# A 42-row tail of the hidden layer, with its high and low parts side by side in one chunk of 106 rows

## The chip, the cores and the metric

The kernel runs on one core of one Trainium2 chip. The metric is the device time of one execution in microseconds. Three runs of the kernel before took 2273.22 us in the median (2272.82 to 2274.33).

## The reference, cut to what matters

The program is a stack of blocks on x of shape (8, 512, 256): a gated cross attention, a mixture of experts, a second attention, and then two identical layers of local attention with a gated feed-forward part. Only the end of these two layers is touched by the change:

```python
DIM = 256; DEPTH = 2; HEADS = 8; DIM_HEAD = 64
HID = int(DIM * 4 * 2 / 3)                 # 682
def _layer(x, wqkv, qs, ksc, wo, lg, lb, w1, b1, w2, b2):
    ...                                    # attention over windows of 128; o is (b, n, 512)
    x = x + o @ wo
    h = shift_token(x)
    h = (h - mu) / jnp.sqrt(var + 1e-05) * lg + lb
    h = h @ w1 + b1                        # (b, n, 2 * 682)
    a, g = jnp.split(h, 2, axis=-1)
    h = a * jax.nn.gelu(g, approximate=False)
    x = x + h @ w2 + b2                    # w2 is (682, 256)
    return x
for l in range(DEPTH):
    x = _layer(x, ...)
```

Inputs, weights and output are float32.

## The kernel before, in words

All work of the layers is in `layer_phase`. A loop over the 2 layers holds a loop over 4 pairs of batch entries, so there are 8 **turns**, and each turn works on two **streams** (s = 0, 1), one batch entry of 512 rows each. Each engine has its own program; semaphores (`Sig`) and a ring of 8 PSUM banks (`Ring`, `ring.take`, `ring.moved`) set the order. TensorE's order in a turn is written out by hand: the q, k, v products, the attention units with the products by wo of stream 0 among them, then the feed-forward part. That last part is `times_w1(0, ..)` with `times_wo(1)` between its pieces, `times_w2(0, 0)`, `times_w1(1, ..)`, `times_w2(0, 1)`, the 16 transposes of the next input (`turn_y`, L1886), `times_w2(1, 0)` and `times_w2(1, 1)`.

A product with float32 accuracy is made of three products of the rounded type fp32r. Weights and data are split into a high part (rounded to fp32r) and a low part (what is left), and `split_matmul` issues high by high (L124), high by low (L125) and low by high (L126). Each is one matmul instruction with its own weight load.

The 682 hidden values lie on partitions in MH = 6 chunks m: five of 128 rows and a last one of TAIL = 42 rows. `HH[s]` holds the high parts; it shares memory with `QKT[s]`, the turned queries and keys of the attention, so that what lies in it is overwritten every turn. `hidden(s, m, True)` names the place of the low part; for m = 5 it is in a tile of the attention's scores or probabilities. The chain for one chunk is: TensorE writes bank a (and g); ScalarE applies Gelu (L1858, `GL`); VectorE multiplies (`hidden_whole`, L1716); ScalarE rounds (`hidden_high`, L1845); VectorE subtracts (`hidden_low`, L1709). `times_w2(s, g)` waits for all six low parts of its stream, and for each of two blocks i of 128 rows runs over m: 6 chunks of three products with 256 columns, the last chunk with 42 rows. These are 4 groups and 8 tail chunks in a turn.

The matrix w2 is split once for each layer by GpSimd ahead of the loop over pairs (L1505 rounds to `W2[0]`, L1508 subtracts to `W2[1]`, two instructions each, the second of each for the tail of 42 rows). `W2[2]` is the unsplit matrix in the memory of `W2[1]`. In a turn GpSimd adds the two parts of the rotated heads and scales the keys (L1515, L1520), multiplies the probabilities by their shares (L1534, L1537), computes 1/std of the layer norm (`rstd_of`, L1523, L1525) and, for each stream after wo has been added, adds b2 (L1543). VectorE's `normalize(s)` is 4 times the pair L1651 (reads `Y`, in SBUF) and L1652 (reads a PSUM bank). VectorE's add of w2's result to the sum is `new_y` (L1726), and that of the output is L1731; the ScalarE queue stores both.

## Time and profile before

| | |
|---|---|
| median of 3 runs | 2273.22 us (2272.82 to 2274.33) |
| the profiled execution's own time | 2276.31 us |
| its span, first to last instruction | 2274.6 us |
| mean granted TensorE clock | 0.863 of full speed |
| TensorE matmul busy | 1764.1 us (78%), 10664 instructions |
| VectorE busy | 1416.5 us (62%) |
| ScalarE busy | 852.8 us (37%) |
| GpSimd busy | 763.8 us (34%) |

PE is TensorE, DVE is VectorE, ACT is ScalarE, POOL is GpSimd. In a timeline the first number is the start in us from the start of the span, the second how long the instructions lasted, then come engine, line, operation, the tiles written and read, sizes, and how many instructions are merged (x). A matmul's size is given as weight rows by weight columns, then data rows by data columns. Matmuls are pipelined, so what one costs in a row of them is the distance from its start to the next start, not its duration. In square brackets stands how long the engine was idle before, and what ended that.

### The profile page before, as it was taken

The numbers are of one execution on the slowest core, as the hardware profiler recorded it, in microseconds if no ns is written. First come the engines' busy times: TensorE is split into PE (matmuls) and PEld (weight loads), VectorE is DVE, ScalarE is ACT, GpSimd is POOL, SyncE is SP. The second block draws the span as 40 slices with busy tenths as digits, with TensorE's granted clock in tenths as the row PEclk, the third lists the DMA queues.
The fourth block names the chain that finished last, engine by engine and source line by source line (L and its number), as shares of the span: only waits on it lengthen the run. The fifth ranks groups of instructions, "written<-read, shape, count | busy, mean of one in ns | idle before, by whom it ended". The sixth has DMA issues, their size and how long they took to land.

```text
span 2274.6 us, 36822 instructions
## 1 busy us (share of the span) xinstructions
PE 1764.1 (78%) x10664; PEld 1420.8 (62%) x10664; DVE 1416.5 (62%) x4185; ACT 852.8 (37%) x2211; POOL 763.8 (34%) x671
## 2 busy tenths in 40 slices
PE   6678763225647588898899898897889889889888
PEld 6656553214425466686686676676678667667667
DVE  2468876764116687567558558657756755865864
ACT  2223211001201057337337337424733733733742
POOL 1023322302752265136116207305513512620630
PEclk8588875555878789999899999998999989999999
DMA  6265414102534420010010010030001001001001
GB/s 222 77 185 149 131 54 131 38 0 68 109 49 150 161 91 20 20 39 20 19 39 20 10 48 20 10 109 28 20 20 39 20 20 39 20 11 47 20 11 47
DMA packets 128835, 132.37 MB, mean 58 GB/s; under 512 B 34188, under 2 KB 118880, under 8 KB 127616
## 3 DMA queue, kind: packets, MB, share of 16 engines
q1 hardware_dynamic: 86400, 79.39, 11.6%
q10 hardware_dynamic: 36096, 42.08, 5.3%
q0 software_dynamic: 6144, 8.52, 2.3%
q8 instruction: 95, 1.56, 0.3%
q14 instruction: 100, 0.82, 0.1%
HBM read 82.56 MB, written 47.42 MB: 57 GB/s over the span
## 4 chain that ended last, share of the span: by engine, by line
PE 46%; DVE 9%; issue 5%; ACT 4%; DMA 0%; ACTq 0%; DVEq 0%; POOL 0%; POOLq 0%; SPq 0%; PEldq 0%
PE layer_bank L124 11%; PE layer_bank L125 10%; PE layer_bank L126 10%; PE layer_bank L2005 4%; PE layer_bank L1992 4%; PE layer_bank L1978 4%; ACT layer_scores L1829 2%; PE layer_bank L1902 2%; DVE layer_o L1651 1%; DVE layer_o L1652 1%; PE layer_bank L1920 1%; DVE layer_probsT_r L1709 1%; PE layer_bank L1886 1%; DVE layer_ss L1613 1%; DVE layer_scores L1581 1%
## 5 line engine op out<-in xcount | busy, mean ns | idle before, releaser
L1515 POOL TENSOR_TENSOR layer_along_t<-layer_along_t,layer_scores 128x1024 f32<-128x1024 f32 x64 | 174.1, 2720 | 369.2 <-DVE layer_scores L1582 363.9
L1829 ACT ACTIVATE layer_scores<-layer_scores,layer_nmax 128x256 f32<-128x256 f32 (+1 forms) x512 | 240.0, 474 | 64.2 <-DVE layer_nmax L1678 64.2
L1678 DVE CUSTOM_DVE_ANT_0 layer_scores<-layer_bank,layer_mask 128x256 f32<-128x256 f32 (+1 forms) x512 | 169.8, 387 | 50.4 <-PE layer_bank L1978 45.1
L124 PE MATMUL layer_bank<-layer_wqkv_high,layer_hT 128*128 128x512 f32 x384 | 159.4, 415 | 32.4 <-DVE layer_wqkv_low_r L1567 24.2
L1992 PE MATMUL layer_bank<-keep_ident,layer_scores 128*128 128x128 f32 x896 | 133.2, 289 | 53.0 <-DVE layer_o L1652 24.6
L1858 ACT ACTIVATE layer_scores<-layer_bank,layer_b_g 128x512 f32<-128x512 f32 x96 | 66.0, 687 | 262.0 <-PE layer_bank L126 262.0
L1992 PEld LDWEIGHTS layer_bank<-keep_ident,layer_scores 128*128 128x128 f32 x896 | 99.4, 145 | 96.2 <-issue 35.4
L125 PE MATMUL layer_bank<-layer_wqkv_low_r,layer_hT 128*128 128x512 f32 x384 | 154.1, 401 | 0.0
L126 PE MATMUL layer_bank<-layer_wqkv_high,layer_oT 128*128 128x512 f32 x384 | 153.9, 401 | 0.0
L124 PE MATMUL layer_bank<-layer_hT,layer_w_high 128*128 128x512 f32 (+1 forms) x352 | 140.5, 399 | 15.5 <-DVE layer_oT L1666 15.5
L1534 POOL TENSOR_TENSOR layer_scores<-layer_scores,layer_rden 128x256 f32<-128x256 f32 (+1 forms) x128 | 103.1, 826 | 134.4 <-DVE layer_rden L1625 134.4
L1978 PE MATMUL layer_bank<-layer_qkT 64*128 64x256 f32 (+1 forms) x1024 | 138.8, 392 | 11.2 <-DVE layer_scores L1582 6.1
L124 PE MATMUL layer_bank<-layer_w_high,layer_qkT_r 128*128 128x256 f32 (+1 forms) x384 | 128.0, 333 | 17.7 <-DVE layer_probsT_r L1709 17.7
L125 PE MATMUL layer_bank<-layer_oT,layer_w_high 128*128 128x512 f32 (+1 forms) x352 | 139.7, 397 | 0.0
L126 PE MATMUL layer_bank<-layer_hT,layer_w_low_r 128*128 128x512 f32 (+1 forms) x352 | 139.2, 396 | 0.0
L1537 POOL TENSOR_TENSOR layer_scores<-layer_scores,layer_rden 128x1024 f32<-128x1024 f32 x64 | 121.2, 1893 | 38.0 <-DVE layer_rden L1625 38.0
L2005 PE MATMUL layer_bank<-layer_probsT,layer_v 128*64 128x128 f32 (+1 forms) x1280 | 131.4, 340 | 0.0
L596 PE MATMUL mlstm_bank<-mlstm_xT,mlstm_cT 128*128 128x512 f32 (+3 forms) x256 | 101.7, 520 | 37.3 <-DVE mlstm_weights L538 20.4
L1811 ACT ACTIVATE layer_scores<-layer_bank 128x512 f32<-128x512 f32 x128 | 75.2, 600 | 143.8 <-PE layer_bank L126 111.5
L1580 DVE TENSOR_TENSOR layer_along_t<-layer_bank,layer_along 128x512 f32<-128x512 f32 x128 | 84.8, 663 | 59.0 <-ACT layer_scores L1811 37.4
L125 PE MATMUL layer_bank<-layer_w_low_r,layer_qkT_r 128*128 128x256 f32 (+1 forms) x384 | 114.7, 299 | 0.0
L608 PEld LDWEIGHTS mlstm_bank<-mlstm_v,mlstm_weights 128*128 128x128 f32 x640 | 92.7, 215 | 29.2 <-DVE mlstm_weights L538 15.6
(300 smaller groups left out, 4569.7 us busy)
## 6 DMA issues: line engine op xcount, KB each, us to landing
layer_y<-y SPq DMA_DIRECT2D x18, 512.0 KB, 3.8
mlstm_m<-running_max SPq DMA_DIRECT2D x8, 1024.0 KB, 9.3
layer_along_t<-x SPq DMA_DIRECT2D x16, 512.0 KB, 4.4
y<-layer_o ACTq DMA_DIRECT2D x16, 512.0 KB, 3.6
out<-layer_along_t ACTq DMA_DIRECT2D x16, 512.0 KB, 4.0
expert_rows<-router_row ACTq DMA_DIRECT2D x8, 528.0 KB, 4.6
nrm_ctx<-ctx SPq DMA_DIRECT2D x8, 512.0 KB, 7.7
nrm_x<-x SPq DMA_DIRECT2D x8, 512.0 KB, 7.8
```

The lines of the kernel that those rows point to most:

```text
L124: nc.tensor.matmul(out, wh, dh, start=start, stop=False)
L125: nc.tensor.matmul(out, wh, dl, start=False, stop=False)
L126: return nc.tensor.matmul(out, wl, dh, start=False, stop=stop)
L596: mm = nc.tensor.matmul(scores["qk", k, g][:, at:at + n], CT[s][:, kd, j * P:(j + 1) * P], XT[s][:, kd, h % 2, j * P:S], start=True, stop= ...
L1515: nc.gpsimd.tensor_tensor(T1[i][:], T1[i][:], T2[i], ALU.add).then_inc(*roped.up())
L1534: ins = nc.gpsimd.tensor_tensor(x, x, share.broadcast_to([P, 2, (i + 1) * P]), ALU.mult)
L1537: ins = nc.gpsimd.tensor_tensor(x, x, rden[u % RB][:].unsqueeze(2).broadcast_to([P, NT, 2 * P]), ALU.mult)
L1678: ins = nc.vector.tensor_tensor_reduce(SM[k % RB][:, c, own, :], psum[:, own, :], mask[:, own, :], -1.0, 3.0e38, ALU.add, ALU.min, nmax[k ...
L1829: ins = nc.scalar.activation(x, x, ACT.Exp, bias=nmax[k % RB][:, c:c + 1], scale=-1.0, accum_out=den[k % RB][:, c:c + 1])
L1978: mm = nc.tensor.matmul(banks[b][:, (i * 2 + a) * P:(i * 2 + 2) * P], QKT[s][part, pair, w * P:(w + 1) * P], QKT[s][part, PAIRS_H + pair, ...
L1992: mm = nc.tensor.transpose(bank[:, (2 * i + a) * P:(2 * i + a + 1) * P], SM[u % RB][:, 2 * b + i, a, :], K.ident[:])
L2005: mm = nc.tensor.matmul(bank[b * LD:(b + 1) * LD, first * P:last * P], V[s][:, j, 2 * pair + b, :], part, start=(n == 0), stop=(n == len(b ...
```

## The change

The tail chunk of each stream gets one place of 106 rows (WIDE = 64 + 42) in `HH[s]`: the high part at rows 0 to 41, the low part at rows 64 to 105, rows between them zero. `W2[0]` gets the high part of w2's tail at rows 0 to 41 and once more at rows 64 to 105; `W2[1]` gets the low part at rows 0 to 41 and zeros below. Two products of 106 rows then give high by high plus low by high, and high by low. The rows that have to be zero are cleared by GpSimd: in `W2` once at the start of the phase, in `HH[s]` once for each turn and stream, ahead of L1543. ScalarE waits for that (`cleared`) before it rounds a tail chunk. GpSimd copies the tail's high part of w2 to rows 64 to 105 once for each layer, after a wait for its own two roundings. SyncE waits for the clearing of `W2` before it loads w2.

```diff
@@ hidden
+            if low and m == MH - 1:
+                return HH[s][P // 2:, m, :]
@@ semaphores
-        ... (("weights_high", 3), ("weights_split", 3), ("w2_split", 4)))
+        ... (("weights_high", 3), ("weights_split", 3), ("w2_split", 5)))
+        cleared = Sig(R.sem("rest_cleared"), STREAMS)
@@ sync, ahead of the load of w2
+                    sp.wait_ge(mset, 5)
@@ gpsimd, once
-                for x in (mask, shift, carry):
-                    nc.gpsimd.memset(x[:], 0.0).then_inc(mset, 1)
-                pool.wait_ge(mset, 3)
+                for x in (mask[:], shift[:], carry[:], plain(W2[0][:, MH - 1, :]), plain(W2[1][:, MH - 1, :])):
+                    nc.gpsimd.memset(x, 0.0).then_inc(mset, 1)
+                pool.wait_ge(mset, 5)
@@ gpsimd, once for each layer, between the roundings and the subtractions
+                    hold(pool, K.pool_passed, *w2_split.now(l))
+                    nc.gpsimd.tensor_copy(W2[0][P // 2:WIDE, MH - 1, :], W2[2][0:TAIL, MH - 1, :]).then_inc(*w2_split.up())
@@ gpsimd, in each turn, for s in two
-                            pool.wait_ge(*ring.moved(t, ("wo", s, NT // 2 - 1)))
+                            hold(pool, K.pool_passed, *ring.moved(t, ("wo", s, NT // 2 - 1)))
+                            nc.gpsimd.memset(plain(HH[s][:, MH - 1, :]), 0.0).then_inc(*cleared.up())
                             nc.gpsimd.tensor_tensor(O[s][:, :, D:2 * D], Y[s][:], b2[:]..., ALU.add).then_inc(*yb2.up())
@@ scalar, hidden_high
+                            if m == MH - 1:
+                                act.wait_ge(*cleared.at(t, s + 1))
@@ tensor, times_w2
-                                for m in range(MH):
-                                    r = P if m < MH - 1 else TAIL
-                                    mm = split_matmul(nc, bank[:, i % 2 * D:(i % 2 + 1) * D],
-                                                      (HH[s][0:r, m, i * P:(i + 1) * P], hidden(s, m, True)[0:r, i * P:(i + 1) * P]),
-                                                      [x[0:r, m, :] for x in W2[0:2]], start=(m == 0), stop=(m == MH - 1))
+                                out, block = bank[:, i % 2 * D:(i % 2 + 1) * D], slice(i * P, (i + 1) * P)
+                                for m in range(MH - 1):
+                                    split_matmul(nc, out, (HH[s][:, m, block], hidden(s, m, True)[:, block]),
+                                                 [x[:, m, :] for x in W2[0:2]], start=(m == 0), stop=False)
+                                nc.tensor.matmul(out, HH[s][0:WIDE, MH - 1, block], W2[0][0:WIDE, MH - 1, :], start=False, stop=False)
+                                mm = nc.tensor.matmul(out, HH[s][0:WIDE, MH - 1, block], W2[1][0:WIDE, MH - 1, :], start=False, stop=True)
```

`hold` is a wait followed by an increment of a counter on the same engine. TensorE's wait ahead of `times_w2(0, 0)` counts 5 in place of 4.

## Rows read from the trace of the kernel before

**Rows 1.** The page's chain of work that ended last, by line.
```profile
PE layer_bank L124 11%; PE layer_bank L125 10%; PE layer_bank L126 10%; PE layer_bank L2005 4%; PE layer_bank L1992 4%; PE layer_bank L1978 4%; ACT layer_scores L1829 2%; PE layer_bank L1902 2%; DVE layer_o L1651 1%; DVE layer_o L1652 1%; PE layer_bank L1920 1%; DVE layer_probsT_r L1709 1%; PE layer_bank L1886 1%; DVE layer_ss L1613 1%; DVE layer_scores L1581 1%
```

**Rows 2.** Groups by line and shape, TensorE: line, shapes, count, busy us, mean ns.
```profile
L124 PE MATMUL layer_bank<-layer_w_high,layer_qkT_r 42*128 42x256 f32 x64 | 26.5, 414 | 0.0
```

**Rows 3.** Timeline of TensorE around one tail chunk, last turn, times_w2(1, 0).
```profile
2260.39 0.28 PE L126 MATMUL layer_bank<-layer_w_high,layer_scores_r 128*128 128x256 f32 x1
2260.60 0.38 PE L124 MATMUL layer_bank<-layer_w_high,layer_qkT_r 42*128 42x256 f32 x1
2260.82 0.28 PE L125 MATMUL layer_bank<-layer_w_low_r,layer_qkT_r 42*128 42x256 f32 x1
2260.94 0.28 PE L126 MATMUL layer_bank<-layer_w_high,layer_scores_r 42*128 42x256 f32 x1
2261.15 0.39 PE L124 MATMUL layer_bank<-layer_w_high,layer_qkT_r 128*128 128x256 f32 x1
2261.37 0.28 PE L125 MATMUL layer_bank<-layer_w_low_r,layer_qkT_r 128*128 128x256 f32 x1
2261.49 0.28 PE L126 MATMUL layer_bank<-layer_w_high,layer_qkT_r 128*128 128x256 f32 x1
```

**Rows 4.** The same around a tail chunk of times_w2(0, 0), last turn.
```profile
2230.94 0.41 PE L126 MATMUL layer_bank<-layer_w_high,layer_probsT_r 128*128 128x256 f32 x1
...
2231.66 0.41 PE L125 MATMUL layer_bank<-layer_w_low_r,layer_qkT_r 42*128 42x256 f32 x1
2231.88 0.41 PE L126 MATMUL layer_bank<-layer_w_high,layer_probsT_r 42*128 42x256 f32 x1
...
2232.60 0.41 PE L125 MATMUL layer_bank<-layer_w_low_r,layer_qkT_r 128*128 128x256 f32 x1
```

**Rows 5.** Waits of TensorE: who, for whom, us in total, times, mean us.
```profile
PE layer_bank L1992 <- DVE layer_o L1652: 24.6, 8, 3.1
...
PE layer_bank L124 <- DVE layer_probsT_r L1709: 17.7, 8, 2.2
```

**Rows 6.** Timelines of VectorE and TensorE, last turn, around times_w2(1, 0).
```profile
2253.66 1.46 DVE L1709 TENSOR_TENSOR layer_scores_r<-layer_scores,layer_qkT_r 128x512 fp32r<-128x512 f32 x2
...
2258.66 0.36 PE L124 MATMUL layer_bank<-layer_w_high,layer_qkT_r 128*128 128x256 f32 x1
```

**Rows 7.** The chain in order of time, where two turns meet.
```profile
2090.03 3.75 issue
```

**Rows 8.** Timeline of GpSimd, last turn.
```profile
2190.23 2.36 POOL L1543 TENSOR_TENSOR layer_o<-layer_y,layer_b 128x1024 f32<-128x1024 f32 x1
2212.26 2.40 POOL L1543 TENSOR_TENSOR layer_o<-layer_y,layer_b 128x1024 f32<-128x1024 f32 x1 [19.67 <-DVE layer_y L1632]
2218.29 0.23 POOL L1523 TENSOR_SCALAR layer_vare<-layer_stats 128x4 f32<-128x4 f32 x1 [3.63 <-DVE layer_stats L1646]
```

**Rows 9.** Timeline of VectorE, last turn, in normalize(0).
```profile
2188.52 1.83 DVE L1651 TENSOR_SCALAR layer_o<-layer_y,layer_stats,layer_rstd 128x128 f32<-128x128 f32 x1
...
2190.60 2.07 DVE L1651 TENSOR_SCALAR layer_o<-layer_y,layer_stats,layer_rstd 128x128 f32<-128x128 f32 x1
...
2192.92 0.33 DVE L1651 TENSOR_SCALAR layer_o<-layer_y,layer_stats,layer_rstd 128x128 f32<-128x128 f32 x1
```

**Rows 10.** Groups by line and shape, GpSimd: count, busy us, mean ns.
```profile
L692 POOL MEMSET router_zero<- 128x1056 f32 x1 | 1.0, 977 | 6.2 <-POOLq L2050 6.2
L1505 POOL CAST layer_w_high<-layer_w_low 42x256 fp32r<-42x256 f32 x2 | 0.8, 390 | 0.0
...
L1478 POOL MEMSET layer_mask<- 128x256 f32 x1 | 0.3, 311 | 0.0
```

**Rows 11.** Timelines of GpSimd and VectorE at the start of layer 0.
```profile
820.08 2.40 POOL L1515 TENSOR_TENSOR layer_along_t<-layer_along_t,layer_scores 128x1024 f32<-128x1024 f32 x1
...
820.14 2.37 DVE L1589 TENSOR_SCALAR layer_norm<-layer_norm 128x16 f32<-128x16 f32 x1
```

**Rows 12.** Timeline of GpSimd at the start of layer 1.
```profile
1555.28 2.41 POOL L1515 TENSOR_TENSOR layer_along_t<-layer_along_t,layer_scores 128x1024 f32<-128x1024 f32 x1 [12.43 <-DVE layer_scores L1582]
```

More of the change, by code:

```diff
@@ L1392, in layer_phase @@
         weights = (("wqkv", Wqkv), ("wo", Wo), ("w1", W1))
-        w_high, w_split, w2_split = (Sig(R.sem(n), c) for n, c in (("weights_high", 3), ("weights_split", 3), ("w2_split", 4)))
+        w_high, w_split, w2_split = (Sig(R.sem(n), c) for n, c in (("weights_high", 3), ("weights_split", 3), ("w2_split", 5)))
         tabs = Sig(R.sem("scaled_tables"), 4)
@@ L1541, in _ @@
                         for s in two:
-                            pool.wait_ge(*ring.moved(t, ("wo", s, NT // 2 - 1)))
+                            hold(pool, K.pool_passed, *ring.moved(t, ("wo", s, NT // 2 - 1)))
+                            nc.gpsimd.memset(plain(HH[s][:, MH - 1, :]), 0.0).then_inc(*cleared.up())
                             nc.gpsimd.tensor_tensor(O[s][:, :, D:2 * D], Y[s][:], b2[:].unsqueeze(1).broadcast_to([P, NT, D]), ALU.add).then_inc(*yb2.up())
                         rstd_of(1)
-                        for x in (pstep, k_ready, roped, shares, yb2, rs):
+                        for x in (cleared, pstep, k_ready, roped, shares, yb2, rs):
                             x.close()
@@ L2021, in _ @@
                         turn_normed(1)
-                        pe.wait_ge(*w2_split.at(l, 4))
+                        pe.wait_ge(*w2_split.at(l, 5))
                         times_w2(0, 0)
```

## The prediction, on record before the changed kernel ran

> **What bounds the kernel now.** I read four views. The page's chain of work that ended last comes first: L124, L125 and L126, the three products of `split_matmul`, lead it with 11, 10 and 10% [rows 1]. So TensorE's own issue of split products is the longest thing on the path, and an instruction taken out of it counts. Second, the groups by shape: 64 matmuls on L124 have 42 rows, which is 8 tail chunks in each of 8 turns, 3 products each [rows 2]. Third, the timeline of TensorE inside `times_w2`, for the distances between starts. Fourth, TensorE's waits and the timelines of its neighbours, to see whether time saved in `times_w2` reaches the end.
>
> **A tail chunk now, full clock.** The reader is to see in [rows 3] that products of 128 rows start 0.12 us apart (2261.37 to 2261.49), and that this pace breaks at both borders of the tail chunk. The five distances from the last 128-row product before the chunk to the second one after it are 0.21, 0.22, 0.12, 0.21 and 0.22, in sum 0.98 us. Five ordinary ones would be 0.59 (at 0.118, the mean over many of them, 0.12 in the rows). So the chunk pays 0.39 us, about 0.10 at each of four places, for going from 128 rows to 42 and back, more than three times what one of its products costs.
>
> **The same at half clock.** In [rows 4] an ordinary distance is 0.22 (2231.66 to 2231.88; 0.213 in the mean): the granted clock is at 1.2 GHz, its lower level, after TensorE waited 2.2 us for L1709 ahead of `times_w2(0, 0)` [rows 5]. There the five distances make 1.66 us.
>
> **What goes.** With 106 rows in both products I take it that the borders cost nothing, so that five distances become four ordinary ones: 0.47 in place of 0.98, a saving of 0.51 us for a chunk. From below, if the borders keep their price, only one ordinary distance goes, 0.12. I take the upper end because what changes at these borders in the rows is the number of rows and nothing else: type, columns and length of the data are the same on both sides.
> The Trainium skill ("TensorEngine Tiling (Array Packing)", Available Configurations and Key Properties) lists splits of the array at 128, 64 and 32 rows and says that changing the mode drains TensorE. By that rule 42 rows may run as 64 and 106 rows need all 128, so that the switch goes; read strictly on the row counts alone (106 is not 128) it would stay and the saving would be the lower one. The breaks in [rows 3] agree with a drain; no row here has between 65 and 127 rows of weights.
>
> **Turn by turn.** Six of the eight chunks have split products on both sides: 6 x 0.51 = 3.06. The chunk ahead of the transposes of `turn_y` keeps some change of kind at its end: between 0.31 and 0.51, taken as 0.40. The last chunk of the turn has nothing behind it; VectorE's `new_y` waits for its end, so entry (0.10 + 0.10) and the product (0.12, and rounding down) count: 0.31. That is 3.77 us for a turn, 30.2 for eight.
> At half clock a chunk saves 1.66 - 4 x 0.213 = 0.81, which is 0.30 more. It concerns `times_w2(0, 0)` alone; over the turns it holds from neither to both of its two chunks, in all about half, 8 x 0.30 = 2.4. But if the slow stretch ends by time and not by work, the freed time is filled with w1's products at the same half clock and the extra is nothing. Between 0 and 2.4 I take 1.1.
>
> **Does it reach the end?** Ahead of `times_w2(0, 0)` TensorE waits for stream 0's low parts; the chain behind that wait is not changed, so the 2.2 us stay and all that follows moves earlier by the two chunks. `times_w2(0, 1)` and the transposes then cover the chain of stream 1: its last low part ends at 2253.66 + 1.46 = 2255.12, and `times_w2(1, 0)` starts at 2258.66 [rows 6], 3.5 us of cover against the 0.9 us that w2(0, 1) loses. What comes behind the turn is a chain from `new_y` through L1731, ScalarE's store and 3.75 us of issue to the first squares of the next turn [rows 7]; it starts from the last product of w2(1, 1) and moves with it.
>
> **The clearing in each turn.** A memset of 128x512 on GpSimd is not in the trace. Between 128x256 (311 ns) and 128x1056 (977 ns) [rows 10] a straight line gives 0.52 us. For stream 1 it lies ahead of L1543 at 2212.26, which ends 3.6 us before `rstd_of(1)` is due [rows 8]: hidden, and beyond that cover it would push normalize(1) one for one. ScalarE's new wait on `cleared` finds it long done (stream 0 some 35 us, stream 1 some 40 us ahead); behind that wait on ScalarE only the next chunk's Gelu is queued.
> For stream 0 it is not hidden. L1651 lasts 0.33 us alone, but 1.83 and 2.07 while GpSimd runs L1537 and L1543 [rows 9]: the second starts at 2190.60 and ends at 2192.67, just after L1543 does (2190.23 + 2.36 = 2192.59) [rows 8]. TensorE waits 3.1 us in each turn for the L1652 behind it [rows 5], so this is on the path. With the memset first, GpSimd is free again at about 2190.8. Then the second L1651, which has been waiting, slips in between memset and L1543, as the first did between L1537 and L1543; L1543 ends about 0.75 later and now it is the third L1651 that waits for it. After it only a pair and a half of VectorE's work is left in place of two and a half (0.58 a pair). Net about +0.2 us. If the second doesn't slip in, all of the 0.52 and the longer wait count: +0.6. If the memset were no obstacle at all: 0. I take 0.2, 1.6 us over 8 turns (0 to 4.8).
> The Trainium skill ("SBUF — State Buffer", Who interferes with whom) says that a GpSimd instruction and a VectorE `tensor_scalar` in a two-port mode exclude each other for the whole instruction. [Rows 9] agree with that for L1537 and L1543; for a memset no row here shows it.
>
> **Once.** At the start of layer 0 GpSimd goes from w2's split straight to L1515 (820.08, no idle time) and VectorE's L1589 is held 2.37 us by it [rows 11]; the new copy costs what L1505's tail does, 0.39 [rows 10], and a wait of 0.1: +0.5 us, on the path (0 to 0.8). At layer 1 GpSimd idles 12.4 us before L1515 [rows 12]: hidden. The two memsets of W2 at the start (0.3 each) delay the masks, for which TensorE and VectorE wait behind the input's DMA: nothing, 0.6 at most. SyncE's new wait is met long before.
>
> **Sum.** 30.2 + 1.1 - 1.6 - 0.5 = 29.2 us off the profiled execution's 2276.3 gives 2247.1. That execution is 3.1 above the median of the runs, so the runs should show 2244.0. Its own range: all bounds for it 2276.3 - 3.1 - 32.6 = 2240.6, all against it 2273.2 - 30.2 + 4.8 + 0.8 + 0.6 = 2249.2, and where the slow stretches of the clock fall may shift by some us either way: 2237 to 2252.
>
> **Rivals.** (A) *106 rows count as another kind too*, and the borders keep their price. Against: above. Then 64 x 0.12 = 7.7 and at half clock some 0.8 more, less 2.1: 6.4 off, 2266.8. Chance 0.07.
> (B) *One border stays*, entry or exit, for instance since two products with the same weights follow each other in a new way. 0.31 in place of 0.51 for a chunk: 64 x 0.31 = 19.8, less 2.1: 2255.5. Chance 0.05.
> (C) *Slower: the half-clock stretch behind the wait for L1709 grows into `times_w1(1, ..)`.* For: it follows a wait of TensorE that stays, and its length differs from turn to turn, from nothing to the whole of `times_w2(0, 0)`, so it is not tied to the work. Against: TensorE's stream gets denser. A stretch costs half its length where TensorE bounds; to eat the 29.2 us it must grow by 7.3 us in each turn, and by 10 us it would cost 40: 2273.2 - 29.2 + 40 = 2284. Chance 0.04.
> (D) *It doesn't reach the end*: the 3.75 us of issue between turns [rows 7] end at a moment that something older sets, and swallow the 3.6 us that a turn gains. For: nothing in the chain explains their length. Against: they begin only behind L1731 and the store, which wait for the last product of the turn. 2273. Chance 0.04.
>
> **Chances.** The forecast 0.80, A 0.07, B 0.05, C 0.04, D 0.04. A measurement of this kernel tells 0.2%, 4.5 us, from no change. Faster: forecast, A and B, 0.92. Same: D, 0.04. Slower: C, 0.04. The range 2237 to 2255 reaches to B's 2255.5, half of whose chance it takes in, and leaves out A, C and D, 0.15, and a little of the forecast's own tails: under 0.2 in all.
>
> **What would show it.** In the timeline of the changed kernel the two products of 106 rows start 0.12 apart from each other and from their neighbours; if gaps of 0.2 stand at the chunk, A or B holds. TensorE's wait for L1709 stays at 2.2 us in the mean, that for L1652 goes from 3.1 to 3.3. One L1651 of the four in normalize(0) lasts about 2 us and stands third, not second. The clock's row tells C, the issue between turns D. The forecast is wrong if the whole is above 2255 or if TensorE's new products are as far apart as the old.

## The result and the profile after

The changed kernel takes 2238.25 us in the median of five runs (2230.84 to 2243.16), against 2273.22 us before (2271.84 to 2274.33). The ratio is 0.9845, with a 95% interval of 0.9825 to 0.9865: 35 us less. The forecast was 2244.0 us, and its range 2237 to 2255. The profiled execution of the changed kernel took 2243.16 us with a span of 2241.4 us; before, these were 2276.31 and 2274.6. So the two traces differ by 33.2 us, and that is the sum which the parts below have to make up.

Lines of the code have moved: L1651/L1652 are now L1658/L1659, L1709 is L1716 and L1716 is L1723, L1537 is L1543, L1543 is L1550 (the memset ahead of it is L1549), L1845 is L1854, L1515 is L1521, L1508 is L1514, L1567 is L1574, L1589 is L1596, L1992 is L2002. The two products of 106 rows are L1961 and L1962.

The page of the changed kernel has this chain by line, which answers [rows 1]:

```profile
PE layer_bank L124 10%; PE layer_bank L125 10%; PE layer_bank L126 10%; PE layer_bank L2002 4%; PE layer_bank L2015 4%; PE layer_bank L1988 3%; ACT layer_scores L1836 3%; PE layer_bank L1911 2%; DVE layer_o L1658 1%; DVE layer_o L1659 1%; PE layer_bank L1929 1%; PE layer_bank L1895 1%; PE layer_bank L1939 1%; DVE layer_probsT L1723 1%; DVE layer_ss L1620 1%
```

From the groups by shape, the first row takes the place of [rows 2], and the second shows the memset that [rows 10] only bounded:

```profile
L1961 PE MATMUL layer_bank<-layer_w_high,layer_qkT_r 106*128 106x256 f32 x64 | 19.1, 298 | 0.0
L1549 POOL MEMSET layer_qkT_r<- 128x512 f32 x16 | 8.4, 526 | 152.9 <-DVE layer_y L1639 152.9
```

TensorE's waits answer [rows 5] (us in total, times, mean):

```profile
PE layer_bank L2002 <- DVE layer_o L1659: 24.9, 8, 3.1
PE layer_bank L124 <- DVE layer_qkT_r L1716: 18.3, 8, 2.3
```

The reader is to see that the kernel is bound as before: the split products still lead the chain. Of the two waits of TensorE that the prediction watched, the one for L1659 is unchanged in mean (3.1 us); the one for L1716 is 18.3 us in all where it was 17.7, and the part on the prediction comes back to these 0.6 us. The timeline of TensorE around one tail chunk of the changed kernel, last turn, `times_w2(1, 0)`, answers [rows 3]:

```profile
2229.00 0.28 PE L126 MATMUL layer_bank<-layer_w_high,layer_scores_r 128*128 128x256 f32 x1
2229.11 0.29 PE L1961 MATMUL layer_bank<-layer_w_high,layer_qkT_r 106*128 106x256 f32 x1
2229.24 0.29 PE L1962 MATMUL layer_bank<-layer_w_low_r,layer_qkT_r 106*128 106x256 f32 x1
2229.36 0.28 PE L124 MATMUL layer_bank<-layer_w_high,layer_qkT_r 128*128 128x256 f32 x1
2229.48 0.28 PE L125 MATMUL layer_bank<-layer_w_low_r,layer_qkT_r 128*128 128x256 f32 x1
```

No start in these rows is 0.2 us from the one before it. From the last 128-row product ahead of the chunk (2229.00) to the second one behind it (2229.48) pass 0.48 us in four distances, where [rows 3] had 0.98 us in five.

Where the 33.2 us lie can be read by stage. The first table of windows is of the kernel before, the second of the changed one, both of the same turn (the second of layer 1): `times_w2(0, 0)`, `times_w1(1, ..)`, `times_w2(0, 1)`, and both groups of stream 1. The columns are the window and its length, then the busy time with the number of instructions of TensorE's matmuls, its weight loads, VectorE, ScalarE and GpSimd, then the granted clock, and the DMA's share and rate in GB/s.

```profile
1867.03:1875.02 7.99, 7.99 (x37) 7.19 (x37) 2.68 (x4) 1.27 (x2) 0.00 (x0) 0.57 0.02 7
1875.02:1890.67 15.65, 15.65 (x68) 12.47 (x68) 6.61 (x10) 5.51 (x9) 0.00 (x0) 1.00 0.01 2
1890.67:1895.60 4.93, 4.93 (x38) 4.40 (x36) 2.25 (x4) 1.95 (x3) 0.00 (x0) 1.00 0.00 0
1897.32:1907.14 9.82, 9.82 (x74) 8.88 (x73) 3.48 (x6) 1.04 (x3) 0.00 (x0) 1.00 0.33 110
```

```profile
1847.83:1853.48 5.65, 5.65 (x35) 5.65 (x35) 2.80 (x4) 1.27 (x2) 0.00 (x0) 0.70 0.01 4
1853.48:1869.02 15.54, 15.54 (x69) 12.35 (x67) 6.61 (x10) 5.52 (x9) 0.00 (x0) 1.00 0.01 2
1869.02:1873.07 4.05, 4.05 (x36) 4.05 (x35) 2.26 (x4) 1.95 (x3) 0.00 (x0) 1.00 0.00 0
1874.73:1882.73 8.00, 8.00 (x70) 8.00 (x69) 3.63 (x6) 1.05 (x3) 0.00 (x0) 1.00 0.40 135
```

Two things are to be seen. At full clock (1.00) the group of `times_w2(0, 1)` goes from 4.93 to 4.05 us and the pair of stream 1 from 9.82 to 8.06 (the stage's end is taken at the start of its last product, 8.06 in seven turns of eight and 8.00 in this one). And the first group, in which part of the time runs at half clock (1.2 in place of 2.4 GHz), loses more: its mean granted clock was 0.57 and is 0.70, and it is 2.34 us shorter, though the same two chunks were changed in it.

Taken from the starts in the timelines (the first squares are ScalarE's, all else is TensorE's) and summed over the eight turns, in us:

```
stage                                      before    after   difference
start of the span to the first q product   808.67   806.38     -2.3
end of a turn to the first squares          63.20    63.52     +0.3
first squares to the first scores          288.31   291.32     +3.0
scores to the first product by w1          588.66   588.89     +0.2
times_w1(0) with times_wo(1)               207.90   208.59     +0.7
times_w2(0, 0)                              56.47    42.15    -14.3
times_w1(1)                                123.49   124.31     +0.8
times_w2(0, 1)                              39.44    32.41     -7.0
turn_y                                      13.76    13.33     -0.4
times_w2(1, 0) and times_w2(1, 1)           78.58    64.42    -14.2
```

The groups of `times_w2`, with `turn_y`, give 35.9 us. The first of them takes 5.02 us before and 4.12 after in a turn in which all of it runs at full clock; by that, the half clock cost it 56.47 - 8 x 5.02 = 16.3 us over eight turns before and 42.15 - 8 x 4.12 = 9.2 after. So 28.8 us are borders and products, and 7.1 are clock. What lies before the layers gives 2.3, which the change can't have made: the work there is the same, and in the executions of the kernels below it takes 799 to 811 us. The rest of the layers loses 5.0 us.

### The profile page after: what moved, and what is told of

Same layout as the page of the kernel before. It is cut to its first block, busy times and chain, and to the rows that moved or that the text cites. A ratio compares the mean times of both kernels' runs of the same rounds, so it can differ in the third digit from the quotient of the medians.

```text
span 2241.4 us, 36736 instructions
## 1 busy us (share of the span) xinstructions
PE 1731.0 (77%) x10600; PEld 1403.1 (63%) x10600; DVE 1417.1 (63%) x4185; ACT 854.6 (38%) x2211; POOL 774.5 (35%) x691
## 4 chain that ended last, share of the span: by engine, by line
PE 46%; DVE 9%; issue 4%; ACT 4%; DMA 0%; DVEq 0%; ACTq 0%; POOL 0%; POOLq 0%; SPq 0%; PEldq 0%
PE layer_bank L124 10%; PE layer_bank L125 10%; PE layer_bank L126 10%; PE layer_bank L2002 4%; PE layer_bank L2015 4%; PE layer_bank L1988 3%; ACT layer_scores L1836 3%; PE layer_bank L1911 2%; DVE layer_o L1658 1%; DVE layer_o L1659 1%; PE layer_bank L1929 1%; PE layer_bank L1895 1%; PE layer_bank L1939 1%; DVE layer_probsT L1723 1%; DVE layer_ss L1620 1%
## 5 line engine op out<-in xcount | busy, mean ns | idle before, releaser
L1521 POOL TENSOR_TENSOR layer_along_t<-layer_along_t,layer_scores 128x1024 f32<-128x1024 f32 x64 | 174.0, 2718 | 346.3 <-DVE layer_scores L1589 341.2
L2002 PE MATMUL layer_bank<-keep_ident,layer_scores 128*128 128x128 f32 x896 | 132.3, 288 | 52.3 <-DVE layer_o L1659 24.9
L2002 PEld LDWEIGHTS layer_bank<-keep_ident,layer_scores 128*128 128x128 f32 x896 | 99.1, 144 | 95.1 <-issue 35.7
L1543 POOL TENSOR_TENSOR layer_scores<-layer_scores,layer_rden 128x1024 f32<-128x1024 f32 x64 | 121.3, 1895 | 38.0 <-DVE layer_rden L1632 38.0
L124 PE MATMUL layer_bank<-layer_w_high,layer_qkT_r 128*128 128x256 f32 x320 | 95.6, 299 | 18.3 <-DVE layer_qkT_r L1716 18.3
L482 ACT ACTIVATE mlstm_decay<-mlstm_m,first_a_columns 128x512 f32<-128x512 f32 (+3 forms) x128 | 59.8, 548 | 128.9 <-DMA mlstm_m<-running_max 71.7
```

Of the source, the lines that this page charges most:

```text
L124: nc.tensor.matmul(out, wh, dh, start=start, stop=False)
L1521: nc.gpsimd.tensor_tensor(T1[i][:], T1[i][:], T2[i], ALU.add).then_inc(*roped.up())
L1543: ins = nc.gpsimd.tensor_tensor(x, x, rden[u % RB][:].unsqueeze(2).broadcast_to([P, NT, 2 * P]), ALU.mult)
L2002: mm = nc.tensor.transpose(bank[:, (2 * i + a) * P:(2 * i + a + 1) * P], SM[u % RB][:, 2 * b + i, a, :], K.ident[:])
```

## The experiments

My theory T: a product whose weights have 42 rows is of another kind for TensorE than one of 128 ("kind" is only a name for what the rows show), and the price is paid at the change from one kind to the other, not for the product; 106 rows are of the same kind as 128. Rivals A and B (106 rows are another kind too; one border stays) had fallen with the timeline above. But it didn't show whether the gain came from the row count or from there being two products with the same data, nor where the kinds part, nor whether it is the number of borders that counts. Four kernels, all made from the kernel before, were measured together with it. The kernel before took 2274.79 us there (2269.64 to 2281.79).

**Three products of 64 rows.** The tail's three products take 64 rows of weights and data instead of 42. The added rows of the weights are zero, so the sum is the same. The matrix w2 is cleared once; ScalarE writes 64 rows of the high part.

```diff
@@ times_w2 (and in the same way in hidden_low and hidden_high)
-                                    r = P if m < MH - 1 else TAIL
+                                    r = P if m < MH - 1 else 64
@@ gpsimd, once
+                    nc.gpsimd.memset(...)      # the last chunk of W2[0] and of W2[1]
```

> The kernel before, three products a tail chunk, but with 64 rows of weights and data in place of 42 (rows 42 to 63 of both parts of w2 are zero). Theory T (what costs is going between products of at most 64 rows and products of more): nothing changes, five distances around a tail chunk still 0.98 us at full clock, 2273 us (2268 to 2276). Rival A (each product of another row count than 128 pays): the same. Rival B (it is only the odd count of 42 rows that costs, 64 would run free): about 64 x 0.39 = 25 us less, 2248.

Measured: 2272.67 us (2267.92 to 2278.73), ratio 0.9994 (0.9978 to 1.0009). No change. The timeline, last turn, `times_w2(1, 0)`, keeps the breaks of [rows 3]:

```profile
2257.97 0.28 PE L126 MATMUL layer_bank<-layer_w_high,layer_scores_r 128*128 128x256 f32 x1
2258.18 0.38 PE L124 MATMUL layer_bank<-layer_w_high,layer_qkT_r 64*128 64x256 f32 x1
2258.41 0.28 PE L125 MATMUL layer_bank<-layer_w_low_r,layer_qkT_r 64*128 64x256 f32 x1
2258.53 0.28 PE L126 MATMUL layer_bank<-layer_w_high,layer_scores_r 64*128 64x256 f32 x1
2258.73 0.39 PE L124 MATMUL layer_bank<-layer_w_high,layer_qkT_r 128*128 128x256 f32 x1
2258.95 0.28 PE L125 MATMUL layer_bank<-layer_w_low_r,layer_qkT_r 128*128 128x256 f32 x1
```

**Three products of 65 rows.** The same with one row more.

```diff
-                                    r = P if m < MH - 1 else 64
+                                    r = P if m < MH - 1 else 65
```

> As e1, with 65 rows. Theory T: the borders cost nothing, six starts around a tail chunk 0.12 us apart, five distances 0.59 instead of 0.98; 64 x 0.39 = 25 us less plus up to 8 us from shorter half-clock stretches: 2248 (2239 to 2251). Rival A (any row count other than 128 pays): as before, 2273. One row decides between them.

Measured: 2246.07 us (2241.36 to 2251.65), ratio 0.9862 (0.9831 to 0.9893). One row of zeros more takes about 27 us off. In the timeline of the same place the breaks are gone:

```profile
2239.18 0.28 PE L126 MATMUL layer_bank<-layer_w_high,layer_scores_r 128*128 128x256 f32 x1
2239.30 0.28 PE L124 MATMUL layer_bank<-layer_w_high,layer_qkT_r 65*128 65x256 f32 x1
2239.43 0.28 PE L125 MATMUL layer_bank<-layer_w_low_r,layer_qkT_r 65*128 65x256 f32 x1
2239.55 0.28 PE L126 MATMUL layer_bank<-layer_w_high,layer_scores_r 65*128 65x256 f32 x1
2239.66 0.28 PE L124 MATMUL layer_bank<-layer_w_high,layer_qkT_r 128*128 128x256 f32 x1
```

From 2239.18 to 2239.66 pass 0.48 us in four distances; with 64 rows the same four make 0.76 (2257.97 to 2258.73), and the fifth, behind the first 128-row product, is broken too (0.22, to 2258.95). So the two kinds part between 64 and 65 rows.

**Three products of 106 rows.** The same with the row count of the change.

```diff
-                                    r = P if m < MH - 1 else 65
+                                    r = P if m < MH - 1 else 106
```

> As e1, with 106 rows and still three products: the border's price without the removed product. Theory T: as e2, 2248 (2239 to 2251), which leaves 64 x 0.12 = 7.6 us (at half clock 0.21 each) for the third product that the changed kernel also drops. Rival C (the changed kernel gained from dropping the product and its weight load, the border only looks like a price because a load is exposed): at most 8 us less than before, 2265 or more.

Measured: 2244.86 us (2242.11 to 2250.42), ratio 0.9864 (0.983 to 0.9897), not to be told from 65 rows. The stages agree: w2(0, 1) and the pair of stream 1 take 34.2 and 68.0 us over the eight turns with either row count. Against the changed kernel's 32.41 and 64.42 the difference, 5.4 us over six chunks in each of eight turns, is 0.11 us a chunk: the third product, at its ordinary pace. So the change has two parts. The row count gives most of it (1.4% of the 1.55%), and folding three products into two the rest. By their times alone this kernel and the changed one are not told apart, as their intervals overlap (0.983 to 0.9897 and 0.9825 to 0.9865); it is the stages that separate them.

**The two tail chunks of a group next to each other.** All rows stay 42, but of the two blocks of a group the first takes the tail last and the second takes it first, so that a group has one pair of borders in place of two.

```diff
-                                for m in range(MH):
+                                order = list(range(MH)) if i % 2 == 0 else [MH - 1] + list(range(MH - 1))
+                                for m in order:
```

> The kernel before with 42 rows and three products, only the order within times_w2 changed: the second block of a group takes its tail chunk first, so that the tails of both blocks stand side by side and a group has one pair of borders instead of two. Theory T: 4 pairs of borders fewer a turn, 32 x 0.39 = 12.5 us less plus up to 4 us of half-clock time: 2260 (2255 to 2263), the distance between the two tails 0.12. Rival C (the price belongs to each small product or chunk and not to the change of kind): 2273.

Measured: 2262.33 us (2257.35 to 2273.97), ratio 0.995 (0.9928 to 0.9971), about 11 us less. The timeline in the last turn, `times_w2(1, 0)`:

```profile
2252.38 0.28 PE L126 MATMUL layer_bank<-layer_w_high,layer_scores_r 128*128 128x256 f32 x1
2252.59 0.38 PE L124 MATMUL layer_bank<-layer_w_high,layer_qkT_r 42*128 42x256 f32 x1
2252.81 0.28 PE L125 MATMUL layer_bank<-layer_w_low_r,layer_qkT_r 42*128 42x256 f32 x1
2252.93 0.28 PE L126 MATMUL layer_bank<-layer_w_high,layer_scores_r 42*128 42x256 f32 x1
2253.05 0.28 PE L124 MATMUL layer_bank<-layer_w_high,layer_qkT_r 42*128 42x256 f32 x1
...
2253.49 0.39 PE L124 MATMUL layer_bank<-layer_w_high,layer_qkT_r 128*128 128x256 f32 x1
```

Six products of 42 rows in a row run 0.12 us apart inside; only the entry (0.21 and 0.22) and the exit break. A product of few rows is no slower by itself. T holds, and the price is that of the borders.

**What the added work of the change costs.** The changed kernel was measured once more (the repeat, below) together with three forms of it; the kernel before took 2273.26 us there (2264.68 to 2278.84). In the first form the memset of each turn and ScalarE's wait for it are gone: ScalarE writes rows 42 to 63 of the place together with the high part, the weights of these rows are zero, and what lies in rows 106 to 127 isn't read. In the second, ScalarE makes the second copy of w2's tail, once in each turn, ahead of its rounding of the hidden chunks and behind a wait for GpSimd's split of w2, so that GpSimd is spared it. The third has both.

```diff
@@ no_clearing
-                            nc.gpsimd.memset(plain(HH[s][:, MH - 1, :]), 0.0).then_inc(*cleared.up())
-                                act.wait_ge(*cleared.at(t, s + 1))
-                            nc.scalar.activation(HH[s][0:r, m, :], hidden(s, m)[0:r, :], ACT.Copy)...
+                            nc.scalar.activation(HH[s][0:(P if m < MH - 1 else P // 2), m, :], hidden(s, m)[...], ACT.Copy)...
@@ late_copy
-                    hold(pool, K.pool_passed, *w2_split.now(l))
-                    nc.gpsimd.tensor_copy(W2[0][P // 2:WIDE, MH - 1, :], W2[2][0:TAIL, MH - 1, :]).then_inc(*w2_split.up())
+                        act.wait_ge(*w2_split.at(l, 4))
+                        nc.scalar.activation(W2[0][P // 2:WIDE, MH - 1, :], plain(W2[0][0:TAIL, MH - 1, :]), ACT.Copy).then_inc(*w2_twice.up())
```

> The changed kernel once more, as the measure for the next three. The median stays between 2231 and 2244 us. In the timeline times_w2(0, 0) takes 4.1 us, or 5.6 where the clock falls, in no turn the 8.0 of the kernel before, if the shorter half-clock stretches are a property of the kernel; if they were luck of one execution, stretches of 8 - 0.9 us show up.

> The changed kernel without GpSimd's clearing in each turn: rows 42 to 63 of the place in HH are written by ScalarE with its rounding (64 rows in place of 42, same time), what stands there meets the zero rows of both parts of w2. Theory T (the clearing costs nothing, since the VectorE instruction behind it slips in at another point): the part from the first scores to w1 stays at 73.6 us a turn, total as the changed kernel within 1 us. Rival (the clearing costs the 0.2 us a turn that was forecast): 1.6 us less in all, 73.4 a turn.

> The changed kernel with the copy of w2's tail moved from GpSimd at the head of each layer to ScalarE ahead of the hidden chunks (once in each turn, 42x256). Theory T: the first turn of layer 0 gets its 0.6 us back (from the first square to the first scores 39.6 in place of 40.2) and the first turn of layer 1 its 0.8 us (VectorE's split of wqkv lasts 3.36 again and not 3.81, since GpSimd's subtraction ends before it starts); ScalarE's copy lies in its idle time: 1.4 us less in all. Rival (the two turns differ by chance): the two figures stay at 40.2 and 38.3.

> e6 and e7 together, the best version that the reasons so far give: 1.4 us below the changed kernel if the clearing is free, 3 us if it is not; 2237 or 2235 where the changed kernel takes 2238.

Measured: the changed kernel again 2235.47 us (2234.72 to 2239.21), ratio 0.984 (0.9807 to 0.9873); without clearing 2236.18 (2231.0 to 2242.95), 0.9836; late copy 2236.73 (2231.12 to 2243.26), 0.9851; both 2235.03 (2233.82 to 2235.62), 0.9834. These differences are inside the intervals: no form can be told from the changed kernel by its time. The stages tell more. Without clearing, the stage from the scores to w1, in which `normalize(0)` lies, takes 589.14 us over eight turns, and with it 588.89: the memset costs nothing there. `times_w1(0)` with `times_wo(1)` goes from 26.07 back to 25.99 us a turn, so 0.6 us in all go with the memset and ScalarE's wait. The late copy brings the first turn's stage from the squares to the scores from 40.19 us (40.17 in the repeat) back to 39.63 (39.59 before), and VectorE's subtraction at layer 1 lasts 3.36 us again, as before. Why the memset is free in `normalize(0)` can be read from VectorE's and GpSimd's timelines of the changed kernel, last turn, which answer [rows 8, 9]:

```profile
2161.64 2.29 DVE L1658 TENSOR_SCALAR layer_o<-layer_y,layer_stats,layer_rstd 128x128 f32<-128x128 f32 x1
...
2163.72 0.33 DVE L1658 TENSOR_SCALAR layer_o<-layer_y,layer_stats,layer_rstd 128x128 f32<-128x128 f32 x1
...
2164.29 2.05 DVE L1658 TENSOR_SCALAR layer_o<-layer_y,layer_stats,layer_rstd 128x128 f32<-128x128 f32 x1
...
2161.50 1.89 POOL L1543 TENSOR_TENSOR layer_scores<-layer_scores,layer_rden 128x1024 f32<-128x1024 f32 x1
2163.33 0.52 POOL L1549 MEMSET layer_qkT_r<- 128x512 f32 x1
2163.82 2.43 POOL L1550 TENSOR_TENSOR layer_o<-layer_y,layer_b 128x1024 f32<-128x1024 f32 x1
```

The first L1658 is held through the product by the shares and through the memset as well (2.29 us where [rows 9] have 1.83). The second slips in ahead of the add of b2 (0.33), and the third is held by that (2.05) in place of the second. In all, `normalize(0)` ends 5.74 us after the start of L1543, the product by the shares. In the kernel before it ended 5.76 us after that product, which was L1537 there and whose end is followed by the L1543 of [rows 8]:

```profile
2188.38 1.89 POOL L1537 TENSOR_TENSOR layer_scores<-layer_scores,layer_rden 128x1024 f32<-128x1024 f32 x1
```

The add of b2 ends 4.75 us after the start of that product (2161.50 to 2166.25) and ended 4.21 us after it before (2188.38 to 2192.59), 0.54 later; in exchange one pair of VectorE's less is left behind it, 0.57 us. Without clearing the first two last as before:

```profile
2158.67 1.83 DVE L1656 TENSOR_SCALAR layer_o<-layer_y,layer_stats,layer_rstd 128x128 f32<-128x128 f32 x1
...
2160.74 2.07 DVE L1656 TENSOR_SCALAR layer_o<-layer_y,layer_stats,layer_rstd 128x128 f32<-128x128 f32 x1
```

**The half clock in `times_w2(0, 0)`.** The loss there over eight turns, taken as above, was 16.3 us before, 16.4 with 64 rows, 14.7 with the adjacent tails, 10.7 and 10.7 with 65 and 106 rows, 9.2 in the changed kernel, and 7.7 in its repeat and in each of its three forms. By turns it is none, about 1.5 us, or about 2.9 us; the last stands in four turns of the kernel before (7.96 to 7.99 us against 5.02), in four with 64 rows and in five with the adjacent tails (7.6 to 7.7 against 4.74), and never in a kernel without borders. But these kernels' groups are also shorter. To part the two, the next kernel has no borders and a group as long as before: that of three products of 106 rows, with the tail's high-by-high product issued three more times in `times_w2(0, 0)`.

```diff
@@ times_w2, from three products of 106 rows
+                                if (s, g) == (0, 0):
+                                    for again in range(3):
+                                        mm = nc.tensor.matmul(bank[:, ...], HH[s][0:r, m, ...], W2[0][0:r, m, :], start=False, stop=(again == 2))
```

> This is the kernel of e3_rows106 with the last chunk's three products issued a second time, in times_w2(0, 0) alone (so the last chunk's part is added twice there: the output is changed). Without borders that makes the group of times_w2(0, 0) at full clock 0.7 us longer than e3's, some 5.0 us, which is what the kernel before took, 5.02. It tells apart what the half-clock loss in this group depends on (16.3 us over 8 turns in the kernel before, 10.6 in e3). Theory L (the slow stretch is bound to how long the group lasts): the loss goes back to about 16 us, with turns in which the group is 2.9 us longer than at full clock, as before. Theory B (the long stretches came with the borders): the loss stays near 10.6 us, no turn more than about 1.5 us over its full-clock time. Either way the 0.7 us of work itself adds 5.7 us over 8 turns: about 2250 to 2251 by B, about 2256 by L, with 2273 for the kernel before.

(What is added is the high-by-high product three times, as the diff shows, not each of the three products once; the output then holds this part of the tail four times in the two blocks.) Measured: 2246.93 us (2242.72 to 2249.52), ratio 0.9887 (0.9861 to 0.9912), with 2272.2 (2267.64 to 2277.77) for the kernel before. The windows of `times_w2(0, 0)` and of `times_w1(1)`, in the same turn as above:

```profile
1848.42:1855.02 6.60, 6.60 (x42) 6.60 (x43) 2.67 (x4) 1.27 (x2) 0.00 (x0) 0.74 0.01 5
1855.02:1870.27 15.25, 15.25 (x68) 12.38 (x67) 6.57 (x10) 5.51 (x9) 0.00 (x0) 1.00 0.01 2
```

The group takes 6.5 to 6.6 us in all eight turns. At full clock it would be 4.35 + 6 x 0.118 = 5.06, so the loss is about 1.5 us in every turn, 12.2 in all, and no turn loses 2.9. Theory L, that it is the length of the group, falls; that the long stretches of half clock come with the borders holds over these kernels.

One more rival has to be weighed: the moment at which the clock falls. In the turns of the kernel before that lose 2.9 us it falls 0.8 to 1.2 us after the group's first product, in those that lose 1.5 us at most 0.4 us after it, so the moment could be the cause instead. The granted clock inside `times_w2(0, 0)`, in the turn of the tables above, first of the kernel before and then of the changed one, speaks against that:

```profile
1867.03:1868.02 0.99, 0.99 (x8) 0.99 (x9) 0.99 (x2) 0.36 (x1) 0.00 (x0) 1.00 0.17 57
1868.02:1875.02 7.00, 7.00 (x31) 6.20 (x30) 1.69 (x3) 0.91 (x2) 0.00 (x0) 0.51 0.00 0
```

```profile
1847.83:1848.77 0.94, 0.94 (x8) 0.94 (x9) 0.94 (x2) 0.19 (x1) 0.00 (x0) 1.00 0.07 22
1848.77:1853.48 4.71, 4.71 (x30) 4.71 (x28) 1.86 (x3) 1.08 (x2) 0.00 (x0) 0.64 0.00 0
```

In both the clock is at 2.4 GHz for the first 0.9 to 1.0 us and then falls to 1.2 GHz. In the kernel before it stays there nearly to the end of the group (0.51 in the mean); in the changed one it is back well before (0.64). In all six turns of the changed kernel in which the clock falls it does so 0.7 to 1.1 us after the first product, and all six lose 1.5 us; in the longer group it falls 0.8 and 1.3 us after it in two turns, which lose 1.5 us too. So at the same moment the kernels with borders lose 2.9 us and those without lose 1.5. Three of the four turns that lost 2.9 us lose 1.5 in the changed kernel, and the fourth loses nothing. The shortening by some 1.4 us in each of these four, 5.7 of the 7.1 us, thus goes with the borders; the rest is one stretch fewer. Why a border prolongs the half clock, and why the turns in which it is not seen at all are none with the longer group, one in the kernel before, two in the changed one and three in its repeat, stays open.

## Why the prediction was right, and where it was not

**The borders and the products.** The step from [rows 3] holds. The gain at full clock is 0.90 us a turn in `times_w2(0, 0)`, 0.88 in `times_w2(0, 1)`, 0.05 in `turn_y` and 1.76 in stream 1, in sum 3.6 where 3.77 was forecast, 28.8 us in place of 30.2. Most of what is missing lies in `times_w2(0, 0)`, where two chunks were to give 1.02. The pace of the new products is part of the rest: 2229.11 to 2229.24 and on to 2229.36 are distances of 0.12 to 0.13, and a group of 68 products runs at 8.06/67 = 0.120, not 0.118. The assumption that 106 rows are of 128's kind was argued from the fact that nothing else changes at the border; the changed kernel and that of three products of 106 rows have shown it, and those with 64 and 65 rows where the kinds part. The Trainium skill ("TensorEngine Tiling (Array Packing)", Available Configurations and Key Properties) lists a split at 64 rows and says that a change of mode drains TensorE. The traces agree with the reading that the number of rows decides the mode, with 0.76 us at 64 rows and 0.48 at 65 for the same four distances; that the pause is such a drain is not shown by them.

**The clock was mis-sized.** The term for the half clock was 1.1 us, with 0 and 2.4 as its bounds; it measured 7.1 (8.6 in the repeat of the changed kernel) and lies outside them. The step took the slow stretches as given and asked only what two chunks inside them save. What the runs showed is that the stretches themselves are shorter: of the four turns that lost 2.9 us three lose 1.5 and one loses nothing, while the other four are as before. The trace of the kernel before had the sign: its `times_w2(0, 0)` took 5.02, 6.52 or 7.96 us by turns. I read these as one range of chance lengths and not as two steps.

**The clearing** in each turn was forecast at 1.6 us (0 to 4.8). The order came as written, the second L1658 slipping in and the third held, but the sum did not: TensorE's wait for L1659 stays at 3.1 us where 3.3 was forecast. The term that was mis-sized is the end of the add of b2: it was to come 0.75 us later and comes 0.54 later, as the second L1658 starts before the memset has ended (2163.72 and 2163.85) and holds the add up little (it lasts 2.43 us where it lasted 2.36). Against that stands the pair of VectorE's that is no longer left behind it, 0.57 us, so the two cancel and nothing is lost.

In its place stands a smaller price that was called nothing, 0.08 us a turn in `times_w1(0)`: ScalarE's wait on `cleared`, which was to find it long done. It does, and costs time all the same, for it is queued behind the wait for VectorE's product (L1716 before, L1723 now). These are that product and ScalarE's rounding of stream 0's tail chunk in the last turn, of the kernel before and of the changed one:

```profile
2226.44 0.74 DVE L1716 SCALAR_TENSOR_TENSOR layer_probsT<-layer_bank,layer_b_a,layer_scores 42x512 f32<-42x512 f32 x1
2227.21 0.63 ACT L1845 ACTIVATE layer_qkT_r<-layer_probsT 42x512 fp32r<-42x512 f32 x1 [0.23 <-DVE layer_probsT L1716]
```

```profile
2199.52 0.74 DVE L1723 SCALAR_TENSOR_TENSOR layer_probsT<-layer_bank,layer_b_a,layer_scores 42x512 f32<-42x512 f32 x1
2200.38 0.63 ACT L1854 ACTIVATE layer_qkT_r<-layer_probsT 42x512 fp32r<-42x512 f32 x1 [0.31 <-DVE layer_probsT L1723]
```

From the end of the product to the start of the rounding pass 0.03 us in the first (2227.18 to 2227.21) and 0.12 in the second (2200.26 to 2200.38), and the same two values stand at all 16 tail chunks of each kernel. In the two forms without clearing, which lack this wait, it is 0.03 again; with the late copy, which has it, 0.12. The rounding is on the chain that TensorE waits for ahead of `times_w2(0, 0)`, which is why that wait grew from 17.7 to 18.3 us.

**The heads of the layers.** Layer 0 cost 0.6 us for 0.5: VectorE's L1596 is held for 2.90 us where [rows 11] have 2.37. Layer 1 was called hidden, and that step failed; it costs 0.2 to 0.5 us. The prediction looked for cover in GpSimd's idle time before L1521 [rows 12], but the copy's late end meets another instruction, VectorE's subtraction for wqkv. The first timelines are of the kernel before, the second of the changed one, both VectorE and GpSimd at the start of layer 1:

```profile
1539.30 3.56 POOL L1508 TENSOR_TENSOR layer_w_low_r<-layer_w_low,layer_w_high 128x1280 fp32r<-128x1280 f32 x2
...
1543.33 3.36 DVE L1567 TENSOR_TENSOR layer_wqkv_low_r<-layer_wqkv_low,layer_wqkv_high 128x3072 fp32r<-128x3072 f32 x1 [9.17 <-ACT layer_wqkv_high L1777]
```

```profile
1521.75 0.40 POOL L1511 CAST layer_w_high<-layer_w_low 42x256 fp32r<-42x256 f32 x1 [0.17 <-POOL layer_w_high L1509]
1522.23 3.58 POOL L1514 TENSOR_TENSOR layer_w_low_r<-layer_w_low,layer_w_high 128x1280 fp32r<-128x1280 f32 x2
...
1525.22 3.81 DVE L1574 TENSOR_TENSOR layer_wqkv_low_r<-layer_wqkv_low,layer_wqkv_high 128x3072 fp32r<-128x3072 f32 x1 [8.80 <-ACT layer_wqkv_high L1784]
```

Before, GpSimd's subtraction ended at 1542.86, ahead of VectorE's at 1543.33. With the copy (0.17 idle and 0.40) it ends at 1525.81, 0.59 us after VectorE's has started, and that lasts 3.81 us in place of 3.36. In the repeat of the changed kernel the overlap is 0.34 us and VectorE's lasts 3.56, without clearing 0.40 and 3.62. It is on the path: in all eleven kernels of this text TensorE's first product of the layer starts 0.57 to 0.66 us after VectorE's subtraction ends. The rest of the layer's first turn can't be read for this, as its stage from the squares to the scores varies from 37.5 to 38.6 us over kernels without the copy (38.33 with it). The Trainium skill ("SBUF — State Buffer", Who interferes with whom) says that a VectorE instruction with two inputs in SBUF contends with a GpSimd instruction that reads SBUF; these rows agree, and with the late copy the instruction lasts 3.36 us again.

**What was not foreseen at all.** `times_w1(1)` takes 0.8 us more over eight turns. No product in it was changed, and its length is mostly 15.25 to 15.27, 15.37, 15.54 or 15.65 us by turns and kernels, 15.54 in every turn of the changed one and 15.25 in every turn of the longer group; why stays open. Another 1.6 us lie between the squares and the scores of the six turns that the copies don't touch, where lengths from 35.0 to 35.7 us stand in both kernels. That is no cost of the change: in its repeat these six turns take 210.9 us, 212.8 in the first profile and 211.2 in the kernel before. Before the layers 2.3 us went the other way.

**The sum.** Forecast 29.2 us off the profiled execution, measured 33.2: -1.4 for the borders and products, +6.0 for the clock, +1.6 for `normalize(0)`, +2.3 before the layers, and -4.5 for the rest. The profiled execution of the changed kernel was also 4.9 us above its median, where that of the kernel before was 3.1 above; with these 1.8 the measured time lies 5.8 us below the forecast. The larger part of the forecast, the borders, was right by its mechanism; that the whole came as near as this is in part luck, as the clock's surplus paid for the losses. The range held it, with 1 us to spare at its lower end. Rival C (the half-clock stretch grows) had the place right and the sign wrong. Rival D, that the 3.75 us of issue [rows 7] swallow the gain, fell: the end of a turn to the next squares is 6.9 to 7.1 us within a layer in both kernels, 0.3 us more in sum.

## What to carry to other kernels

Among products of 128 rows, look at the distance between starts at each change of the number of weight rows: here each pair of borders cost 0.39 us, a little more than three products of 256 columns, and filling the short chunk up with rows of zeros took them away at 65 rows, though not at 64. Where a short chunk can't be filled up, put the short ones next to each other. Before calling an added wait free because it is long met, look whether it is queued behind the wait that comes last (the other order was not tried here). Before calling an added instruction of GpSimd hidden, follow its end to VectorE's next instruction with SBUF inputs, not to GpSimd's own next one. And where a stage runs partly at half clock, read its length in every turn: steps in it show a term that a mean hides.

## What the runs showed of the hardware

- TensorE's price at full clock for going between weights of 128 rows and of 42 or 64: starts 0.21 and 0.22 us apart in place of 0.12, at two distances on entry and two on exit. Weights of 65 or 106 rows next to 128 pay nothing. Inside a run of 42-row products the pace is 0.12.
- The half-clock loss behind a wait of 2.2 us comes in steps of about 1.5 us, one or two of them; two were seen only in kernels that have these borders, and not in others in which the clock fell at the same moment of the group.
- A GpSimd memset of 128x512 float32 takes 0.526 us and holds a VectorE `tensor_scalar` that reads SBUF, though it reads nothing itself: 2.29 us in place of 1.83.
- A second wait on ScalarE, long met but queued behind the one that comes last, moves the start of its next instruction from 0.03 to 0.12 us behind the end of what it waited for, at all 16 places.
